# Relative and distance attention: the transposition of P as plain fp32 matmuls with the identity, tiles by twos, position matmuls two heads away from the scores

## The chip, the cores and the metric

The kernel runs on the 8 cores of one Trainium2 chip. Each core computes half of one batch entry (and what that half needs of the whole entry), with no traffic between cores. The metric is the device time of the slowest core in microseconds.

## What is computed

Four layers, each a half feed-forward block, an attention, and the same feed-forward block again, over x of 4 x 512 x 128 in fp32. Two of the four attentions are touched. The first layer's is relative attention with 16 heads of 8 features:

```
q, k, v = heads of xn @ Wq + bq, xn @ Wk + bk, xn @ Wv + bv;   p = heads of pe @ Wp
content = einsum('bihd,bjhd->bhij', q + u_bias, k)
pos = relative_shift(einsum('bihd,jhd->bhij', q + v_bias, p))
attn = softmax((content + pos) * 8 ** -0.5);   out = (attn @ v) @ Wo + bo
```

The last layer's is distance attention, also 16 heads of 8. Its scores are `sim = -(q_row_2 - 2 q k^T + k_col_2) / denom`, that is one factor and one constant per head on q k^T, then softmax, `@ v`, `@ W_proj + b_proj`. Relative attention is computed for all 512 queries, distance attention for the core's own 256. Between them lies a causal attention with 16 heads of 64 (class RotaryAttention), which uses the same code and is not changed.

## The kernel before

The three attentions share one class, LaneCore (line 1142). Its unit of work is a tile: one head, 128 queries, up to 512 keys. Four heads (lanes) with the same queries make a step; relative attention has 16 steps of 4 tiles, distance attention 8, the causal one 64 steps of 2 tiles. A tile i passes through:

- PE `pe_scores` (line 1204): q k^T into one of three PSUM banks. In the two attentions with heads of 8 the operands are split in parts that lie in 32 rows, so head n of lane l sits in rows 32 l to 32 l + 31, and the matmul uses these 32 rows of the array only.
- DVE `dve_least` (line 1217): adds the shifted positions (or the constant), scales, writes to SBUF, and takes the minimum.
- ACT `act_exp` (line 1229), DVE `dve_inverse` (line 1239), POOL scale (line 1194): the softmax.
- PE `pe_turn` (line 1258): the tile P, 128 x 512, is transposed in four pieces of 128 x 128 into one bank of `turns`: two banks (3, 4) in relative attention, three (3, 6, 7) in distance attention, two (3, 6) in the causal one. Before it writes, it waits until the tile that had the bank was copied out.
- `copy`: the transposed tile goes to SBUF, by ACT (line 1270) for odd lanes and by DVE (line 1272) for even ones (causal: by the query block).
- PE `pe_av` (line 1290): once a step, for the step before, the product with V: 16 matmuls of 128 x 32 weights in fp32.

Every engine runs its list in order. With a tile's index i, ACT's list for tile i is: exp of tile i + ahead, copy of tile i if its lane is odd, then the hook. DVE's is: copy of i if even, least of i + ahead, inverse of i + ahead - 1, hook. PE's: the transpositions of `chunk` tiles, then for each of them the scores of i + ahead and the hook; at the end of a step the product with V. `ahead` is 4 in relative and 5 in distance attention, `chunk` is 1 in both and 2 in the causal one.

The hook of relative attention is the position path, five steps ahead. PE multiplies q by p for one head and 128 queries (line 1632, also 32 rows of the array) into bank 6 or 7, ACT copies even ones (line 1622) and DVE odd ones (line 1620) to SBUF, SyncE writes a step of four (1 MB) to a scratch area in DRAM, and reads it back skewed (1.25 MB in two or three transfers). POOL joins the two halves (line 1539) after it has scaled the tiles of a step, and `dve_least` waits for that. Positions exist for steps 0 to 15, so the hook has work in the first 11 of the 16 steps.

Of the kernel before, what the change touches and what calls it, by code (L numbers as in the profile page):

```python
# [31 lines left out]
PAIRS = SHARED + E2 // 2  # L32
LN_EPS = 1e-5
BIG = 1e30
ARENA = 28900
PARTS = (NE + 1) * 4 * HID + 2 * S + 5 * 1024


# [47 lines left out]
class Machine:  # L86


    def __init__(self, ctx, nc, ins, out):
        self.nc, self.ins, self.out = nc, ins, out  # L90
        self.taken = []

        def sb(name, shape, dt=F32):
            return ctx.enter_context(nc.sbuf_tensor(name, shape, dt))

        self.x = sb("x", [P, TB, P])
        self.xn = sb("xn", [P, TB, P])
        self.xn2 = sb("xn2", [P, TB, P])
        self.xt = sb("xt", [P, S])
        self.mats = sb("mats", [P, len(MATS), P])  # L100
        self.cols = sb("cols", [P, len(COLS) + 4 * len(COLS4)])
        self.stacks = sb("stacks", [P, len(STACKS), 4, P])
        self.rows = sb("rows", [1, sum(w for _, w in ROWS)])
        self.mask = sb("mask", [P, 3, NMASK])
        self.own = sb("own", [P, 2])
        self.w2 = sb("w2", [P, 1024])
        self.stats = sb("stats", [P, TB, 6])
        self.mv = sb("mv", [P, TB, 2])
        self.var = sb("var", [P, TB])
        self.rstd = sb("rstd", [P, TB])  # L110
        self.mhalf = sb("mhalf", [P, TB])
        self.small = sb("small", [P, 64])
        self.gates = [sb(f"gate{i}", [P, 64]) for i in range(4)]
        self.arena = sb("arena", [P, ARENA])
        self.parts = sb("parts", [P, PARTS], F32R)
        self.bank = [ctx.enter_context(nc.psum_tensor(f"bank{i}", [P, 512], F32)) for i in range(8)]
        self.loaded = self.sem("consts_loaded")
        self.rest = self.sem("consts_rest")
        self.x_loaded = self.sem("x_loaded")
        self.ln_var = self.sem("ln_var")  # L120
        self.ln_rstd = self.sem("ln_rstd")
        self.ln_norm = self.sem("ln_norm")
        self.ln_turned = self.sem("ln_turned")
        self.ln_out = self.sem("ln_out")
        self.ready = self.sem("mhalf_ready")
        self.cleared = self.sem("cleared")
        self.stored = self.sem("stored")
        self.n_ln = 0
        self.n_norm = 0
        self.n_turn = 0  # L130
# [8 lines left out]
    def carve(self, *shapes, of=None):  # L139
# [10 lines left out]
            at += n  # L150
        assert at <= (ARENA if of is None else PARTS), at
        return out

    def mat(self, name):
        return self.mats[:, MATS.index(name), :]
# [96 lines left out]
class Consts:  # L252
# [25 lines left out]
        eng.wait_ge(m.rest, 16 * len(Consts.REST))  # L278

    def pool(self, eng):  # L280
        eng.memset(self.m.mhalf[:, :], -0.5).then_inc(self.m.ready, 1)
        eng.wait_ge(self.m.ready, 1)

# [858 lines left out]
class LaneCore:  # L1142
# [3 lines left out]
    RING = 8  # L1146

    def __init__(self, m, name, lanes, head, tiles, bufs, q, k, keys, extra, factor, v, rows, share, banks, turns,
                 av, acts, lag, weights, bias, ot, project, ahead, chunk, arrived=None):
        self.m, self.lanes, self.head, self.tiles, self.q, self.k, self.keys = m, lanes, head, tiles, q, k, keys  # L1150
        self.extra, self.factor, self.v, self.rows, self.share, self.arrived = extra, factor, v, rows, share, arrived
        self.lag, self.weights, self.bias, self.ot, self.ahead, self.chunk = lag, weights, bias, ot, ahead, chunk
        self.groups = H // lanes
        self.steps = self.groups * tiles
        self.count = self.steps * lanes
# [93 lines left out]

    def pe_turn(self, eng, i):  # L1250
        s, bank = self.s, self.turns[i % len(self.turns)]
        eng.wait_ge(s.scaled, i + 1)
        if i >= len(self.turns):

            eng.wait_ge(*self.copied(i - len(self.turns)))
        sc = self.slot(self.sc, i)
        for k in range(self.width(i) // P):
            last = eng.transpose(bank[:, k * P:k * P + P], sc[:, k * P:k * P + P], self.m.mat("ident"))  # L1258
        last.then_inc(s.turned, 1)

    def copy(self, eng, i, on_act=False):
# [163 lines left out]
class RelativeAttention:  # L1425
# [11 lines left out]
    def __init__(self, m):  # L1437
# [26 lines left out]
            factor=lambda n: self.FACTOR,  # L1464
            v=lambda n, k: values[:, k, n, :], rows=lambda n: slice(n // 4 * 32, n // 4 * 32 + 32), share=4,
            banks=(0, 1, 2), turns=(3, 4), av=(5,), acts=lambda q, lane: lane % 2 == 1, lag=1,
            weights=[m.mat("ao")], bias="l0_bo", ot=ot, project=0, ahead=4, chunk=1,
            arrived=lambda step: (s.joined, step + 1))
        self.scratch = m.nc.dram_tensor("shift", (2, lanes, (S + 1) * self.PITCH), F32).ap()

# [134 lines left out]
    def pos_copied(self, t):  # L1605

        return (self.s.pos_dve if t % 2 else self.s.pos_act), t // 2 + 1

    def copy_positions(self, eng, t, on_dve=False):
        w, lane = divmod(t, Stack.LANES)  # L1610
        if w >= self.steps or on_dve != (t % 2 == 1):
            return
        s = self.s
        if w >= 2 and lane < 2:

            eng.wait_ge(self.wrote[w % 2], 16 * (w // 2))
        eng.wait_ge(s.pos_ready, t + 1)
# [4 lines left out]
            eng.activation(dst, src, ACT.Copy).then_inc(s.pos_act, 1)  # L1622

    def positions(self, eng, t):
        w, lane = divmod(t, Stack.LANES)
        if w >= self.steps:
            return
        if t >= 2:
# [6 lines left out]
    def pe(self, eng):  # L1635
        m, s = self.m, self.s
        Consts.wait_rest(m, eng)
        eng.wait_ge(s.const, 16)

        def project(name, g, x, banks, ready):  # L1640
            eng.matmul(m.bank[banks[g % len(banks)]][:, :], m.stack(name, g), x, start=True, stop=True).then_inc(ready, 1)
# [164 lines left out]
class DistanceAttention:  # L1806


    def __init__(self, m):
# [21 lines left out]
            factor=lambda n: self.scale[:, n:n + 1],  # L1831
            v=lambda n, k: values[:, k, n, :], rows=lambda n: slice(n // 4 * 32, n // 4 * 32 + 32), share=4,
            banks=(0, 1, 2), turns=(3, 6, 7), av=(4,), acts=lambda q, lane: lane % 2 == 1, lag=1,
            weights=[m.mat("po")], bias="l3_bo", ot=ot, project=5, ahead=5, chunk=1)

    def sync(self, eng):
        m, s = self.m, self.s
# [709 lines left out]
```

## Time and profile before

| | us |
|---|---|
| median of 3 runs (lowest, highest) | 1032.28 (1024.16, 1038.45) |
| the profiled execution | 1025.85 |
| its span on the slowest core, core 3 | 1023.6 |
| spans of the 8 cores | 998.5 to 1023.6 |
| busy on core 3: PE, DVE, ACT, POOL | 841.3, 583.0, 436.6, 325.9 |

The profile shows one execution, and its rows are of core 3 where no other core is named. PE is TensorE's matmuls, PEld its weight loads. TensorE's clock has two levels, and PEclk is the granted clock as a share of the full one (1.0 is 2.4 GHz, 0.5 is 1.2 GHz). The busy time of PE counts each matmul from its start to its modelled end, and overlapping ones once, so a PE that is busy all the time can still be slow: the distance between the starts of two rows of the same kind is what a tile costs.

### The profile page before, as it was taken

Reading aid. Unit: us, or ns where it says so; the run is one execution under the profiler, and the core shown is the slowest. Engines: PE = TensorE matmul, PEld = TensorE weight load, DVE = VectorE, ACT = ScalarE, POOL = GpSimd, SP = SyncE. Lnnn points to the kernel's source line nnn. Section 1 sums busy time; section 2 is a strip of 40 time slices with the busy share of each in tenths; the row PEclk is TensorE's granted clock in tenths of the full one; section 3 lists DMA queues with packets and bytes.
Section 4 is the critical chain, followed back from the end, with each engine's and each line's share of the span. In section 5 each row is a group of like instructions: output and inputs, shape, how many; then the busy total and the mean of one; then the engine's idle time right before and its main releaser. Section 6 shows DMA issues by size and latency. Waiting matters only on the chain. (4 is left out here: it accounts for less than half of the span.)

```text
span 1023.6 us, 13697 instructions; the slowest of 8 cores (998.5 to 1023.6 us)
## 1 busy us (share of the span) xinstructions
PE 841.3 (82%) x4351; PEld 576.7 (56%) x4351; DVE 583.0 (57%) x1505; ACT 436.6 (43%) x980; POOL 325.9 (32%) x400
## 2 busy tenths in 40 slices
PE   4769999795797988885996799779669958878978
PEld 2325555453585335554884576358457737735658
DVE  4445555444443855553547787464578857646554
ACT  2445444341672035553756474310357613226552
POOL 1023334341231723334326573022367500003320
PEclk9555555557797979997997899769589979975579
DMA  8285776800312300003104120100403111100001
GB/s 248 108 252 185 234 229 210 252 12 4 125 40 73 123 0 1 2 2 127 42 1 132 46 85 9 37 1 1 127 22 88 35 64 47 34 0 1 1 23 32
DMA packets 57256, 78.18 MB, mean 76 GB/s; under 512 B 5585, under 2 KB 41441, under 8 KB 56930
## 3 DMA queue, kind: packets, MB, share of 16 engines
q1 hardware_dynamic: 57186, 77.31, 24.2%
q8 instruction: 36, 0.59, 0.2%
q14 instruction: 34, 0.28, 0.1%
HBM read 57.25 MB, written 20.05 MB: 76 GB/s over the span
## 5 line engine op out<-in xcount | busy, mean ns | idle before, releaser
L1229 ACT ACTIVATE arena<-arena,small 128x512 f32<-128x512 f32 (+3 forms) x160 | 105.1, 657 | 202.1 <-DVE small L1217 201.6
L75 PE MATMUL bank<-parts 128*128 128x512 f32 (+1 forms) x354 | 149.8, 423 | 19.6 <-ACT arena L591 8.8
L1258 PE MATMUL bank<-mats,arena 128*128 128x128 f32 x544 | 129.6, 377 | 30.4 <-POOL arena L1194 15.6
L1194 POOL TENSOR_SCALAR arena<-arena,small 128x512 f32<-128x512 f32 (+3 forms) x160 | 99.7, 629 | 163.5 <-DVE small L1239 163.4
L79 PE MATMUL bank<-parts 128*128 128x512 f32 (+1 forms) x354 | 142.0, 401 | 0.0
L76 PE MATMUL bank<-parts 128*128 128x512 f32 (+1 forms) x354 | 141.9, 401 | 0.0
L1258 PEld LDWEIGHTS bank<-mats,arena 128*128 128x128 f32 x544 | 82.3, 188 | 88.1 <-POOL arena L1194 49.2
L1217 DVE CUSTOM_DVE_ANT_0 arena<-bank,arena 128x512 f32<-128x512 f32 (+3 forms) x128 | 75.0, 588 | 72.5 <-PE bank L1204 71.7
L75 PEld LDWEIGHTS bank<-parts 128*128 128x128 f32 x354 | 72.0, 204 | 43.7 <-issue 22.6
L1272 DVE COPY arena<-bank 128x512 f32<-128x512 f32 (+2 forms) x80 | 46.4, 581 | 65.3 <-PE bank L1258 64.1
L79 PEld LDWEIGHTS bank<-parts 128*128 128x128 f32 x354 | 71.7, 203 | 14.8
L76 PEld LDWEIGHTS bank<-parts 128*128 128x128 f32 x354 | 72.2, 204 | 11.7 <-issue 1.0
L1204 PE MATMUL bank<-parts 32*128 32x512 f32 x96 | 69.4, 749 | 5.4 <-DVE parts L1421 3.7
L210 POOL TENSOR_TENSOR rstd<-var,mhalf 128x4 f32<-128x4 f32 (+1 forms) x15 | 14.5, 970 | 181.8 <-DVE var L196 181.8
L877 POOL TENSOR_TENSOR parts<-arena,parts 128x256 fp32r<-128x256 f32 x68 | 52.4, 771 | 51.0 <-ACT parts L869 51.0
L232 PE MATMUL bank<-mats,xn 128*128 128x128 f32 x52 | 14.9, 428 | 62.5 <-DVE xn L201 52.9
L1290 PE MATMUL bank<-arena 128*32 128x128 f32 (+1 forms) x1088 | 66.2, 357 | 0.0
L1290 PEld LDWEIGHTS bank<-arena 128*32 128x32 f32 (+1 forms) x1088 | 47.3, 149 | 26.9 <-issue 24.3
L450 POOL TENSOR_TENSOR parts<-arena,parts 128x256 fp32r<-128x256 f32 (+1 forms) x32 | 34.6, 1097 | 76.7 <-ACT parts L443 76.7
L1113 ACT ACTIVATE arena<-bank 128x512 f32<-128x512 f32 x68 | 40.8, 600 | 39.2 <-PE bank L79 39.1
L591 ACT ACTIVATE arena<-bank,arena 128x512 f32<-128x512 f32 x64 | 42.5, 680 | 26.2 <-PE bank L79 25.9
L1539 POOL TENSOR_TENSOR arena<-arena 128x512 f32<-128x512 f32 x16 | 20.4, 1273 | 102.7 <-DMA arena<-shift 102.7
(305 smaller groups left out, 1536.0 us busy)
## 6 DMA issues: line engine op xcount, KB each, us to landing
shift<-arena SPq DMA_DIRECT2D x16, 1024.0 KB, 5.1
arena<-in_l_w SPq DMA_DIRECT2D x68, 192.0 KB, 2.4
arena<-in_l_w SPq DMA_DIRECT2D x16, 514.0 KB, 5.5
arena<-shift SPq DMA_DIRECT2D x24, 256.0 KB, 7.6
arena<-shift SPq DMA_DIRECT2D x8, 768.0 KB, 7.3
arena<-shift SPq DMA_DIRECT2D x8, 512.0 KB, 8.0
arena<-shift SPq DMA_DIRECT2D x4, 1024.0 KB, 7.7
arena<-in_l_w SPq DMA_DIRECT2D x9, 384.0 KB, 3.1
```

Source lines behind the costliest of these rows:

```text
L75: pe.matmul(out, wh, xh, start=start, stop=False)
L76: pe.matmul(out, wl, xh, start=False, stop=False)
L79: return pe.matmul(out, wh, xl, start=False, stop=stop)
L591: eng.activation(h[:, slot, :], m.bank[2 * which + j][:, :], ACT.Gelu, bias=self.ring[e % self.SLOTS][:, c:c + 1]).then_inc(done, 1)
L877: eng.tensor_tensor(self.wl[:, k, :], self.both(p), self.wh[:, k, :].bitcast(F32), ALU.subtract).then_inc(self.s.w_split, 1)
L1194: eng.tensor_scalar(sc, sc, self.at(self.rc, i), 1.0, ALU.mult, ALU.mult).then_inc(s.scaled, 1)
L1204: eng.matmul(self.banks[i % len(self.banks)][:, 0:self.width(i)], self.q(self.head(group, lane), q), self.k(self.head(group, lane), q), st ...
L1217: eng.tensor_tensor_reduce(self.slot(self.sc, i), self.banks[i % len(self.banks)][:, 0:self.width(i)], self.extra(n, q), self.factor(n), 3 ...
L1229: eng.activation(sc, sc, ACT.Exp, scale=-1.0, bias=self.at(self.stats, i), accum_out=self.at(self.sums, i)).then_inc(s.exp, 1)
L1258: last = eng.transpose(bank[:, k * P:k * P + P], sc[:, k * P:k * P + P], self.m.mat("ident"))
L1272: eng.tensor_copy(dst, src).then_inc(s.copied_dve, 1)
L1290: ins = eng.matmul(self.bank_of(j)[self.rows(n), q * P:q * P + P], self.v(n, k), pt[:, k * P:k * P + P], start=first and k == 0, stop=last ...
```

## The change

Four edits:

1. Relative and distance attention get `busy=1`: the four 128 x 128 pieces of a tile are transposed by plain fp32 matmuls (the piece as weights, the identity as the moving operand) instead of PE's transpose.
2. Both get `chunk=2`, as the causal attention has: two tiles are transposed, then the scores (and positions) of two tiles follow.
3. In `pe_turn` the wait for the copy of the bank's last tile stands ahead of the wait for the scaled tile.
4. The four position matmuls of a step take the lanes in the order 2, 3, 0, 1, so that the position matmul behind the scores of lane l is of lane l + 2 (mod 4), in other rows of the array. Everything that counts positions follows.

A buffer `idle`, a helper `keep_busy` that nothing calls, a memset and a wait for it are added, and the arena is 900 columns smaller.

```diff
@@ pe_turn
         s, bank = self.s, self.turns[i % len(self.turns)]
+        if i >= len(self.turns):
+
+            eng.wait_ge(*self.copied(i - len(self.turns)))
         eng.wait_ge(s.scaled, i + 1)
-        if i >= len(self.turns):
-
-            eng.wait_ge(*self.copied(i - len(self.turns)))
         sc = self.slot(self.sc, i)
         for k in range(self.width(i) // P):
-            last = eng.transpose(bank[:, k * P:k * P + P], sc[:, k * P:k * P + P], self.m.mat("ident"))
+            dst, src = bank[:, k * P:k * P + P], sc[:, k * P:k * P + P]
+            if self.busy:
+                last = eng.matmul(dst, src, self.m.mat("ident"), start=True, stop=True)
+            else:
+                last = eng.transpose(dst, src, self.m.mat("ident"))
@@ RelativeAttention
-            weights=[m.mat("ao")], bias="l0_bo", ot=ot, project=0, ahead=4, chunk=1,
+            weights=[m.mat("ao")], bias="l0_bo", ot=ot, project=0, ahead=4, chunk=2, busy=1,
+    def lane_of(self, t):
+
+        return (t + Stack.LANES // 2) % Stack.LANES
+
     def copy_positions(self, eng, t, on_dve=False):
-        w, lane = divmod(t, Stack.LANES)
+        w, lane = t // Stack.LANES, self.lane_of(t)
...
-        if w >= 2 and lane < 2:
+        if w >= 2 and t % Stack.LANES < 2:
...
     def positions(self, eng, t):
-        w, lane = divmod(t, Stack.LANES)
+        w, lane = t // Stack.LANES, self.lane_of(t)
@@ DistanceAttention
-            weights=[m.mat("po")], bias="l3_bo", ot=ot, project=5, ahead=5, chunk=1)
+            weights=[m.mat("po")], bias="l3_bo", ot=ot, project=5, ahead=5, chunk=2, busy=1)
```

PE's list in relative attention, two tiles of the kernel before. L1258 is the transposition of a tile (first piece, then the other three), L1204 the scores, L1632 a position matmul; the bank is what is written, `scaled` is POOL's scale, `copied_dve` and `copied_act` the copy that frees the bank, `least` DVE's.

```order
L1258 MATMUL bank3<-mats,arena 128x128 [waits l0c_copied_dve,l0c_scaled]
L1258 MATMUL bank3<-mats,arena 128x128 x3
L1204 MATMUL bank0<-parts 128x512 [waits l0c_least]
L1632 MATMUL bank6<-parts 128x512 [waits l0a_pos_act]
L1258 MATMUL bank4<-mats,arena 128x128 [waits l0c_copied_act,l0c_scaled]
L1258 MATMUL bank4<-mats,arena 128x128 x3
L1204 MATMUL bank1<-parts 128x512 [waits l0c_least]
L1632 MATMUL bank7<-parts 128x512 [waits l0a_pos_dve]
```

The same place now (L1267 is the transposition, L1211 the scores, L1647 the positions):

```order
L1267 MATMUL bank3<-mats,arena 128x128 [waits l0c_scaled,l0c_copied_dve]
L1267 MATMUL bank3<-mats,arena 128x128 x3
L1267 MATMUL bank4<-mats,arena 128x128 [waits l0c_scaled,l0c_copied_act]
L1267 MATMUL bank4<-mats,arena 128x128 x3
L1211 MATMUL bank0<-parts 128x512 [waits l0c_least]
L1647 MATMUL bank6<-parts 128x512 [waits l0a_pos_act]
L1211 MATMUL bank1<-parts 128x512 [waits l0c_least]
L1647 MATMUL bank7<-parts 128x512 [waits l0a_pos_dve]
```

Both tiles' scores now stand behind the second tile's transposition, and with it behind the wait for ACT's copy. The order of the kernel's program on ACT is the same before and after; of the new kernel, a pair of tiles in relative attention (L1236 exp, L1637 copy of positions, L1281 copy of the transposed odd tile):

```order
L1281 ACTIVATE arena<-bank4 128x512 [waits l0c_av_ready,l0c_turned]
L1236 ACTIVATE arena,small<-arena,small 128x512 [waits l0c_inverse,l0c_least]
L1637 ACTIVATE arena<-bank6 128x512 [waits l0a_pos_ready]
L1236 ACTIVATE arena,small<-arena,small 128x512 [waits l0c_inverse,l0c_least]
```

The copy that frees bank 4 stands behind two exps and a position copy, as before; what moved is when PE issues the scores that those exps wait for. PE's list in distance attention, three tiles of the kernel before:

```order
L1258 MATMUL bank3<-mats,arena 128x128 x4
L1204 MATMUL bank2<-parts 128x512
L1258 MATMUL bank6<-mats,arena 128x128 x4
L1204 MATMUL bank0<-parts 128x512
L1258 MATMUL bank7<-mats,arena 128x128 x4
```

And now, the same tiles:

```order
L1267 MATMUL bank3<-mats,arena 128x128 x4
L1267 MATMUL bank6<-mats,arena 128x128 x4
L1211 MATMUL bank2<-parts 128x512
L1211 MATMUL bank0<-parts 128x512
L1267 MATMUL bank7<-mats,arena 128x128 x4
```

Here a bank of `turns` comes up again after three tiles, not two, and the scores of two lanes stand side by side.

## Rows read from the trace of the kernel before

**Rows 1.** Spans and granted clock of the cores, two of eight.

```profile
core 1: 1017.2 us, clock 0.805
core 3: 1023.6 us, clock 0.790
```

**Rows 2.** L1258: count, ns min/median/max, first and last start: relative attention, core 3, then core 1.

```profile
L1258 PE MATMUL bank<-mats,arena x256: 272/421/477, 71.0 to 233.6; 128*128 128x128 f32 x128
...
L1258 PE MATMUL bank<-mats,arena x256: 272/421/476, 68.5 to 235.1; 128*128 128x128 f32 x128
```

**Rows 3.** The same in distance attention, core 3, then core 1.

```profile
L1258 PE MATMUL bank<-mats,arena x128: 272/421/476, 926.0 to 980.5; 128*128 128x128 f32 x128
...
L1258 PE MATMUL bank<-mats,arena x128: 272/273/476, 931.6 to 975.2; 128*128 128x128 f32 x128
```

**Rows 4.** Windows, core 3: busy us and count by engine, PEclk, DMA share, GB/s.

```profile
56.00:71.00 15.00, 6.48 (x11) 2.14 (x11) 7.00 (x18) 5.88 (x12) 3.29 (x4) 0.55 1.00 326
71.00:233.60 162.60, 151.66 (x808) 89.76 (x808) 81.23 (x235) 74.64 (x173) 60.31 (x77) 0.53 0.59 180
326.90:330.40 3.50, 3.50 (x5) 1.35 (x4) 0.14 (x1) 0.00 (x0) 0.00 (x0) 0.50 0.31 80
388.60:465.10 76.50, 66.28 (x543) 41.34 (x542) 41.91 (x181) 40.33 (x127) 28.38 (x52) 1.00 0.00 1
```

**Rows 5.** Timeline of relative attention at half clock: start, us, instruction.

```profile
149.80 1.11 PE L1258 MATMUL bank<-mats,arena 128*128 128x128 f32 x4
...
150.84 0.79 PE L1204 MATMUL bank<-parts 32*128 32x512 f32 x1
...
151.67 0.69 DVE L1217 CUSTOM_DVE_ANT_0 arena<-bank,arena 128x512 f32<-128x512 f32 x1
151.99 1.11 PE L1258 MATMUL bank<-mats,arena 128*128 128x128 f32 x4
...
154.18 1.94 PE L1290 MATMUL bank<-arena 128*32 128x128 f32 x32
...
156.05 1.12 PE L1258 MATMUL bank<-mats,arena 128*128 128x128 f32 x4
```

**Rows 6.** Timeline of relative attention at full clock.

```profile
137.07 0.49 PE L1204 MATMUL bank<-parts 32*128 32x512 f32 x1
...
137.60 0.69 DVE L1217 CUSTOM_DVE_ANT_0 arena<-bank,arena 128x512 f32<-128x512 f32 x1 [0.36 <-PE bank L1204]
...
137.92 0.58 ACT L1622 ACTIVATE arena<-bank 128x512 f32<-128x512 f32 x1
...
138.39 0.71 ACT L1229 ACTIVATE arena<-arena,small 128x512 f32<-128x512 f32 x1
...
139.10 0.58 ACT L1270 ACTIVATE arena<-bank 128x512 f32<-128x512 f32 x1
...
139.83 1.08 PE L1258 MATMUL bank<-mats,arena 128*128 128x128 f32 x4 [0.78 <-ACT arena L1270]
```

**Rows 7.** Timeline of the causal attention at full clock, two banks, chunk 2.

```profile
434.64 0.30 PE L1258 MATMUL bank<-mats,arena 128*128 128x128 f32 x1 [0.79 <-ACT arena L1270]
```

**Rows 8.** Timeline of distance attention at full clock.

```profile
969.77 0.66 PE L1258 MATMUL bank<-mats,arena 128*128 128x128 f32 x4
970.36 0.50 PE L1204 MATMUL bank<-parts 32*128 32x512 f32 x1
970.79 0.66 PE L1258 MATMUL bank<-mats,arena 128*128 128x128 f32 x4
...
972.81 1.08 PE L1290 MATMUL bank<-arena 128*32 128x128 f32 x32
```

**Rows 9.** Timeline: the first scores of relative attention, three lanes.

```profile
63.85 0.80 PE L1204 MATMUL bank<-parts 32*128 32x512 f32 x3 [1.94 <-DVE parts L1421]
```

**Rows 10.** Timeline, full clock: four plain fp32 matmuls of 128 x 128, two records each.

```profile
248.90 1.16 PE L345 MATMUL bank<-mats,arena 128*128 128x128 f32 x8
```

**Rows 11.** Waits in relative attention, 71 to 242 us: total, times, longest.

```profile
POOL arena L1539 <- DMA arena<-shift: 58.8, 12, 8.8
```

More of the change, by code:

```diff
@@ L34 @@
 BIG = 1e30
-ARENA = 28900
+ARENA = 28000
 PARTS = (NE + 1) * 4 * HID + 2 * S + 5 * 1024
@@ L115, in __init__ @@
         self.parts = sb("parts", [P, PARTS], F32R)
+        self.idle = sb("idle", [P, S], F32R)
         self.bank = [ctx.enter_context(nc.psum_tensor(f"bank{i}", [P, 512], F32)) for i in range(8)]
@@ L152, in carve, with keep_busy @@
         return out
+    def keep_busy(self, pe, bank, n):
+        for _ in range(n):
+            pe.matmul(bank[:, :], self.idle[:, 0:P], self.idle[:, :], start=True, stop=True)
     def mat(self, name):
@@ L280, in pool @@
     def pool(self, eng):
+        eng.memset(self.m.idle[:, :].bitcast(F32), 0.0)
         eng.memset(self.m.mhalf[:, :], -0.5).then_inc(self.m.ready, 1)
@@ L1148, in __init__ @@
     def __init__(self, m, name, lanes, head, tiles, bufs, q, k, keys, extra, factor, v, rows, share, banks, turns,
-                 av, acts, lag, weights, bias, ot, project, ahead, chunk, arrived=None):
+                 av, acts, lag, weights, bias, ot, project, ahead, chunk, busy=0, arrived=None):
         self.m, self.lanes, self.head, self.tiles, self.q, self.k, self.keys = m, lanes, head, tiles, q, k, keys
         self.extra, self.factor, self.v, self.rows, self.share, self.arrived = extra, factor, v, rows, share, arrived
-        self.lag, self.weights, self.bias, self.ot, self.ahead, self.chunk = lag, weights, bias, ot, ahead, chunk
+        self.lag, self.weights, self.bias, self.ot, self.ahead, self.chunk, self.busy = lag, weights, bias, ot, ahead, chunk, busy
         self.groups = H // lanes
@@ L1251, in pe_turn @@
         s, bank = self.s, self.turns[i % len(self.turns)]
-        eng.wait_ge(s.scaled, i + 1)
         if i >= len(self.turns):
             eng.wait_ge(*self.copied(i - len(self.turns)))
+        eng.wait_ge(s.scaled, i + 1)
         sc = self.slot(self.sc, i)
         for k in range(self.width(i) // P):
-            last = eng.transpose(bank[:, k * P:k * P + P], sc[:, k * P:k * P + P], self.m.mat("ident"))
+            dst, src = bank[:, k * P:k * P + P], sc[:, k * P:k * P + P]
[3 more added lines that the diff above has]
+                last = eng.transpose(dst, src, self.m.mat("ident"))
         last.then_inc(s.turned, 1)
@@ L1638, in pe @@
         eng.wait_ge(s.const, 16)
+        eng.wait_ge(m.ready, 1)
         def project(name, g, x, banks, ready):
```

## The prediction

> **What bounds the kernel now.** I read the cores first: core 3 is the slowest, core 1 close behind [rows 1]. Then the instances of L1258, the transposition of P. On core 3 it runs from 71.0 to 233.6 us in relative attention, 162.6 us [rows 2], and from 926.0 to 980.5 in distance attention, 54.5 us [rows 3]: together a fifth of the span, and all that the change touches. The windows then show what bounds these stretches [rows 4]: PE is busy 151.66 of 162.60 us, DVE 81.23, ACT 74.64, POOL 60.31, and the clock is 0.53, so PE works nearly all the time at half speed. The causal attention runs the same class at 1.00 with PE busy 66.28 of 76.50.
>
> The timeline gives the price of a tile. At half clock a tile of relative attention takes 151.99 - 149.80 = 2.19 us and the product with V 156.05 - 154.18 = 1.87 us a step [rows 5], so two tiles with their half of V take 4.38 + 0.93 = 5.31 us. A tile without positions has only the scores behind the transposition. I take 1.77 us for it: 1.04 us from the transposition to the scores [rows 5], and then 0.73, an estimate between the 0.43 at full clock [rows 8] and twice that. Its pair is 4.46. The 22 pairs with positions and the 10 without give 116.8 + 44.6 = 161.4 us, of which some 8 lie outside the first and last start of L1258 (the last two products with V, the last pairs without scores). Against 162.6 measured, about 9 us are stalls. Their cause is in the waits: POOL waits 58.8 us, 12 times, up to 8.8, for the skewed positions from DRAM [rows 11], and most of it is hidden.
>
> **The plain matmul.** A transposition of 128 x 128 is one record: 256 for 64 tiles [rows 2]. A plain fp32 matmul of that size is two: eight records for four matmuls take 1.16 us at full clock [rows 10], where four transpositions take 0.66 [rows 8]. So a tile costs 0.50 us more at full clock, and at half clock twice the 0.43 to 0.50, 0.85 to 1.0; I take 0.85. If nothing else changed it would cost 64 x 0.85 + 32 x 0.85 = 82 us at half clock. It pays only if the clock rises, or where PE waits anyway.
>
> **Tiles by twos, and the lanes of the positions.** Scores of different lanes use different rows of the array and run together: three take 0.80 us [rows 9], where one at half clock takes 0.79 [rows 5]. In the new order two scores and two position matmuls of four different lanes stand side by side. I take all four at the price of one, 0.73 us at half clock behind the transposition instead of 1.15 (151.99 - 150.84) a tile [rows 5]. The bound on the other side is that they overlap in nothing, 2 x 1.15 a pair. PE's own work in a pair is then, at half clock, 1.04 + 3 x 0.85 + 0.73 + 0.93 = 5.25 us, and at full clock 0.59 + 3 x 0.50 + 0.43 + 0.5 = 3.0 (0.59 and 0.43 from [rows 8], half of the 1.08 of V from the same). So at half clock PE alone would be where it was.
>
> But PE's work doesn't set the pace of relative attention any more. There are two banks for transposed tiles, and the copy that frees the odd tile's bank is ACT's, behind the exps of both tiles that PE scores after this pair, and a position copy. Before, the scores of the even tile stood ahead of the odd tile's transposition, so ACT had done the first exp by then. Now the chain from one odd tile's transposition to the next goes: transposition to scores 0.59 + 0.50 = 1.09 [rows 8, 10]; scores to least 0.53; least to exp 0.79; that exp 0.71; position copy to the second exp 0.47; that exp 0.71; copy to the transposition it frees 0.73 [rows 6]. The sum is 5.03 us a pair at full clock. At half clock the two first terms are 1.04 + 0.85 = 1.89 and 151.67 - 150.84 = 0.83 [rows 5], the rest is the same 3.41: 6.13. The wait exists before, in small: 0.78 us at 139.83 [rows 6], and 0.79 us in the causal attention, which has two banks and tiles by twos [rows 7]. The product with V and the even tile's transposition (1.0 + 1.1 us) fit in the 3.9 us between the scores and the end of the chain. Without positions the chain loses the 0.47: 4.56, and at half clock 5.66, or 6.1 where V stands between; 5.8 on average.
>
> Relative attention between the first and last L1258 is then, at full clock throughout, 22 x 5.03 + 10 x 4.56 = 156.3, less 6 at the ends, 150 us; at half clock 22 x 6.13 + 10 x 5.8 = 192.9, less 8, 185 us. Which clock? The work of PE in a pair is 3.0 of 5.03 us at full and 5.25 of 6.13 at half. Before, PE was busy nearly throughout and its clock was 0.53 on average [rows 4]; but most of what it did there used a quarter of the rows or was a single-record transposition. No row shows this mix. The causal attention kept full clock with PE idle an eighth of the time [rows 4]; the new loop idles two fifths of it. I expect it to rise soon, since at half clock PE is dense with full-array work, and to fall back again in the idle pieces. I take two thirds of the time at full clock, nearer to the causal row than to the row of before: 1 / (0.667 / 150 + 0.333 / 185) = 160 us. Stalls on DMA: a step becomes little shorter (10.0 to 10.6 us), and POOL's scale has more than 1 us of slack in the pair behind V; I keep 4 of the 9 us. The term is 164 us, against 162.6 on core 3 and 166.6 on core 1 [rows 2].
>
> **Distance attention** has three banks, so the chain above spans two pairs and asks for only some 2.7 us each; PE sets the pace. At full clock a pair is 0.59 + 3 x 0.46 + 0.43 = 2.4 us (0.46 as the middle of 0.43 and 0.50, 12 more records), and V is 1.0 a step [rows 8]: 5.8 a step, 46 for eight, less 3.5 at the ends. Here PE is never idle, and I expect full clock after a few us: a dense stretch of plain matmuls in another stage stood at 0.50 for its first 3.5 us [rows 4], and little more is needed if PE stays busy. 5 us at half clock cost 2.5. Together 45 us, for every core. Core 3 had 54.5, core 1 only 43.6, since its clock rose earlier [rows 3]. So the slowest core gains 9.5 us, and core 1 loses 1.4.
>
> **The rest.** The wait order inside `pe_turn` costs nothing, as both must be met. The memset on POOL and PE's wait for it lie in the first microseconds under the loading of the constants. The smaller arena moves nothing.
>
> **The sum.** Core 3: 1023.6 + 1.4 - 9.5 = 1015.5. Core 1: 1017.2 - 2.6 + 1.4 = 1016.0. The slowest core goes from 1023.6 to about 1016, 7.6 us less. The execution took 1025.85, 2.25 above its span, and the median of the runs is 1032.28; the difference carried over gives 1032.28 - 7.6 = 1024.7, and I say 1024.
>
> **Rivals.**
>
> *Full clock throughout.* If the plain matmuls keep the clock up for good, relative attention takes 150 + 4 = 154 us: core 3 1005.5, core 1 1006. That is 17.6 less, 1015. For it speaks that a pair has twice the full-array records; against it the idle 2 us in every pair. The Trainium skill (TensorE: Matmul & The Clock Gate, PE-mode transpose) says that transpose-mode doesn't count as busy for the clock, by which the change would turn a stretch without countable work into one with it, and this rival would be the likeliest. The trace agrees only in part: core 1's distance attention and the causal one ran at full clock with transposes as the largest part of their work.
>
> *The chain isn't there*, because engines overlap more than the rows say, or ACT's copies come sooner. Then the next bound is DMA and DVE: 2.36 MB a step at the 326 GB/s of a full stretch [rows 4] are 7.2 us, so 11 x 7.2 + 5 x 5.8 = 108 us and 4 of stalls, 50 less than before: 963 + 9 = 972. Against it stand [rows 6, 7], which show the wait itself.
>
> *Slower: relative attention stays at half clock.* The place is the same chain, at 6.13 us a pair: 185 + 4 = 189 us, 22 to 26 more. Core 3 is 1040.5, core 1 1041, 17 more, 1050. It decides if less than a third of the time is at full clock; with none in distance attention either (16 x 4.3 + 6 x 1.87 = 80 us) it is 25 + 26 more, 1076. Against it: at half clock PE has 5.25 us of work in 6.13, nearly all in the full array.
>
> *The change doesn't do what it says*: the four matmuls of different lanes don't run together. At full clock they still fit in the slack of the chain in relative attention; in distance attention a pair costs 0.4 more, 6 us: 1028.
>
> **Chances.** The forecast (with its last variant) 0.55, full clock throughout 0.2, the chain not binding 0.1, half clock 0.15. The range leaves out the chain that isn't there, and the worst of half clock: 995 to 1050. A difference of 2%, about what a measurement of this kernel can tell from no change, is 20.6 us: below 1011.6 lie the third rival and nearly half of full clock throughout, with some of the forecast's spread, 0.26; above 1052.9 half of the slow rival and a little more, 0.14; between them 0.6.
>
> **What would show it.** Right: in relative attention L1267 waits for ACT's L1281 once a pair, odd tiles' transpositions start about 5 us apart, PE is busy clearly less than the 0.93 of before, with a clock between 0.7 and 0.95; distance attention takes 44 to 46 us on all cores at full clock. Wrong: a pair in 4 us or less (the chain), a clock near 0.5 or at 1.0 in relative attention (the share), the four matmuls starting one behind the other (the lanes), or a distance attention above 48 us.

## The result, and the profile after

The changed kernel takes 1043.05 us (median of 20 runs) against 1030.25 us for the kernel before (20 runs): ratio 1.0146, 95% interval 1.0114 to 1.0179. It is slower, by less than 2%. The forecast was 1024 us, 8 less than before; the sign was wrong. The ratios here and below leave out slow executions, but the profiles of the experiments e9 and e10 fell on such ones, so where their stage times and their ratios disagree, the ratios count.

The cores of the changed kernel, three of eight:

```profile
core 0: 1038.2 us, clock 0.850
...
core 3: 1027.2 us, clock 0.850
core 4: 1015.4 us, clock 0.853
```

The clock rose from 0.790 to 0.850 on core 3 [rows 1] and the time did not fall. The transposition's line (now L1267), first and last start, core 3, relative and then distance attention:

```profile
L1267 PE MATMUL bank<-mats,arena x512: 274/275/582, 69.5 to 246.4; 128*128 128x128 f32 x171
...
L1267 PE MATMUL bank<-mats,arena x256: 275/275/579, 940.3 to 986.2; 128*128 128x128 f32 x128
```

Relative attention takes 176.9 us here, 162.6 before [rows 2], and distance attention 45.9, 54.5 before [rows 3]. On core 0, the slowest, relative attention takes 185.4. Over the eight cores the means are, from the first to the last start of the transposition:

| kernel | span | relative | distance |
|---|---|---|---|
| before | 1011.9 | 160.5 (153.1 to 166.6) | 48.2 (43.3 to 54.5) |
| after | 1026.8 | 178.8 (171.6 to 185.6) | 45.9 (45.5 to 46.4) |

So 18.3 us are lost in the one stage and 2.3 won in the other; the rest is 1.0 shorter, which makes the 15.0 of the span. The same two stretches as windows of core 3 (busy us and count of PE, PEld, DVE, ACT, POOL; clock, DMA share, GB/s):

```profile
69.50:246.40 176.90, 125.71 (x1063) 101.55 (x1064) 79.88 (x235) 71.48 (x173) 60.40 (x77) 0.80 0.58 168
940.30:986.20 45.90, 45.40 (x475) 38.80 (x475) 34.15 (x104) 30.51 (x75) 21.40 (x31) 0.95 0.01 2
```

In relative attention PE was busy 151.66 of 162.60 us at clock 0.53 [rows 4]; now it is busy 125.71 of 176.90 at 0.80. PE got its clock, its work takes less time, and it waits 51 us. No engine is near its limit, and the DMA share is 0.58: the stage is bound by waits. What waits for what (total, times, longest), 71 to 242 us, after and then, in the last line, before:

```profile
POOL arena L1550 <- DMA arena<-shift: 52.5, 11, 5.8
...
PE bank L1267 <- ACT arena L1281: 34.3, 20, 2.2
...
PE bank L1267 <- POOL arena L1201: 16.2, 9, 3.4
...
PE bank L1258 <- POOL arena L1194: 12.6, 5, 4.7
```

POOL's wait for the skewed positions is shorter in sum than the 58.8 us before [rows 11], but PE now waits longer behind it, 16.2 us at POOL's scale (L1201), beside the forecast wait for ACT's copy (L1281). It did so before too: of the 12.6 us, 4.7 lie ahead of the first transposition and 7.8 within the stage. Over the eight cores this wait of PE within the stage is 8.3 us on average before (4.0 to 13.9) and 18.6 after (13.0 to 27.5, the most on core 0). Timeline of one step (start, us, instruction; L1637 is ACT's position copy, L1514 SyncE's write to DRAM and L1538 the first of the two or three transfers of a read):

```profile
153.40 0.36 SPq L1514 DMA_DIRECT2D shift<-arena  x1
...
153.87 0.43 SPq L1538 DMA_DIRECT2D arena<-shift  x1
...
156.83 1.16 PE L1267 MATMUL bank<-mats,arena 128*128 128x128 f32 x8
...
157.66 0.72 ACT L1236 ACTIVATE arena<-arena,small 128x512 f32<-128x512 f32 x1 [3.40 <-DVE small L1224]
...
158.38 0.58 ACT L1637 ACTIVATE arena<-bank 128x512 f32<-128x512 f32 x1
...
158.86 0.71 ACT L1236 ACTIVATE arena<-arena,small 128x512 f32<-128x512 f32 x1
...
159.57 0.58 ACT L1281 ACTIVATE arena<-bank 128x512 f32<-128x512 f32 x1
...
160.20 1.16 PE L1267 MATMUL bank<-mats,arena 128*128 128x128 f32 x8 [2.22 <-ACT arena L1281]
...
161.29 0.49 PE L1211 MATMUL bank<-parts 32*128 32x512 f32 x1
...
161.29 0.49 PE L1647 MATMUL bank<-parts 32*128 32x512 f32 x1
...
161.30 0.50 PE L1211 MATMUL bank<-parts 32*128 32x512 f32 x1
...
161.30 0.50 PE L1647 MATMUL bank<-parts 32*128 32x512 f32 x1
...
163.99 1.26 POOL L1550 TENSOR_TENSOR arena<-arena 128x512 f32<-128x512 f32 x1 [5.50 <-DMA arena<-shift]
164.18 0.36 SPq L1514 DMA_DIRECT2D shift<-arena  x1
...
165.23 2.02 POOL L1201 TENSOR_SCALAR arena<-arena,small 128x512 f32<-128x512 f32 x3
...
166.06 3.56 PE L1267 MATMUL bank<-mats,arena 128*128 128x128 f32 x16 [3.25 <-POOL arena L1201]
...
173.41 2.07 PE L1267 MATMUL bank<-mats,arena 128*128 128x128 f32 x8 [2.22 <-ACT arena L1281]
...
178.61 0.36 SPq L1514 DMA_DIRECT2D shift<-arena  x1
...
179.07 2.13 SPq L1538 DMA_DIRECT2D arena<-shift  x1
```

Two things are to be seen. The chain over ACT's copy is there as forecast: PE ends at 157.99, waits 2.22 us and starts the step's last tile at 160.20, when ACT has done two exps and a position copy; the four matmuls of four lanes start together. And there is a second circle. The read at 153.87 lands so late that POOL's join starts at 163.99, 10.1 us after its issue; the scale of the next step's tiles stands behind the join on POOL, and the first transposition of that step starts at 166.06. That step's last tile starts at 173.41, its position matmuls stand behind it, and their copies release the write of a later step at 178.61. On SyncE's list the next read but one stands behind that write (L1538 at 179.07). So every read starts a circle of two steps, from SyncE's issue over the transfer, POOL, PE and the copies back to SyncE's issue:

| from, to | after, core 3 | before, core 3 |
|---|---|---|
| write issued, read issued | 0.47 | 0.46 |
| read issued, join | 10.12 | 8.77 |
| join, first tile | 2.07 | 2.20 |
| first tile, last tile of the step | 7.35 | 6.58 |
| last tile, write | 5.20 | 3.27 |
| two steps | 25.21 | 21.28 |

(Other turns in the stage took 21.3 to 25.9 us; over ten steps it is 11.9 a step.) Of the 3.93 us between the columns, 1.35 lie in the transfer, from the read's issue to the join; why it took longer is not shown. The column of before comes from rows of core 3's timeline:

```profile
155.26 0.36 SPq L1503 DMA_DIRECT2D shift<-arena  x1
155.72 0.44 SPq L1527 DMA_DIRECT2D arena<-shift  x1
...
164.49 1.28 POOL L1539 TENSOR_TENSOR arena<-arena 128x512 f32<-128x512 f32 x1 [5.01 <-DMA arena<-shift]
165.75 2.03 POOL L1194 TENSOR_SCALAR arena<-arena,small 128x512 f32<-128x512 f32 x3
...
166.69 1.12 PE L1258 MATMUL bank<-mats,arena 128*128 128x128 f32 x4
...
173.27 1.11 PE L1258 MATMUL bank<-mats,arena 128*128 128x128 f32 x4
...
176.54 0.36 SPq L1503 DMA_DIRECT2D shift<-arena  x1
```

In this turn PE does not wait: its own work takes 2 x 10.64 us and sets the period. But the circle has hardly any room. From the start of POOL's scale to the transposition it releases it is 0.94 us here (165.75 to 166.69), and 0.83 us where PE does wait for it (165.23 to 166.06 after): 0.1 us to spare. In four other places of the stage PE did wait at POOL's scale, up to 4.7 us; with the positions a step further ahead (e7, below) no such wait is left on core 3. So the kernel before stood at the edge of the circle and partly over it.

### The profile page after: what moved, and what is told of

The parts are those of the page before. It is cut to its first block and busy times, and to the rows that moved or that the text cites. A ratio compares the mean times of both kernels' runs of the same rounds, so it can differ in the third digit from the quotient of the medians.

```text
span 1038.2 us, 14466 instructions; the slowest of 8 cores (1015.4 to 1038.2 us)
## 1 busy us (share of the span) xinstructions
PE 799.8 (77%) x4735; PEld 590.2 (57%) x4735; DVE 582.1 (56%) x1505; ACT 431.9 (42%) x980; POOL 326.9 (31%) x401
## 5 line engine op out<-in xcount | busy, mean ns | idle before, releaser
L1236 ACT ACTIVATE arena<-arena,small 128x512 f32<-128x512 f32 (+3 forms) x160 | 104.6, 654 | 217.0 <-DVE small L1224 216.5
L1267 PE MATMUL bank<-mats,arena 128*128 128x128 f32 x768 | 125.1, 322 | 69.2 <-POOL arena L1201 35.1
L75 PE MATMUL bank<-parts 128*128 128x512 f32 (+1 forms) x354 | 149.5, 422 | 22.8 <-ACT arena L598 9.6
L1267 PEld LDWEIGHTS bank<-mats,arena 128*128 128x128 f32 x768 | 111.3, 227 | 87.3 <-issue 39.8
L1201 POOL TENSOR_SCALAR arena<-arena,small 128x512 f32<-128x512 f32 (+3 forms) x160 | 99.8, 628 | 172.4 <-DVE small L1246 172.3
L1301 PE MATMUL bank<-arena 128*32 128x128 f32 (+1 forms) x1088 | 55.1, 302 | 0.0
L598 ACT ACTIVATE arena<-bank,arena 128x512 f32<-128x512 f32 x64 | 42.5, 679 | 25.9 <-PE bank L79 25.6
L1301 PEld LDWEIGHTS bank<-arena 128*32 128x32 f32 (+1 forms) x1088 | 40.0, 127 | 19.4 <-issue 17.9
L966 DVE TENSOR_TENSOR arena<-arena,bank 128x512 f32<-128x512 f32 x52 | 35.7, 687 | 20.6 <-PE bank L79 20.6
```

The source lines that it names most:

```text
L75: pe.matmul(out, wh, xh, start=start, stop=False)
L598: eng.activation(h[:, slot, :], m.bank[2 * which + j][:, :], ACT.Gelu, bias=self.ring[e % self.SLOTS][:, c:c + 1]).then_inc(done, 1)
L1201: eng.tensor_scalar(sc, sc, self.at(self.rc, i), 1.0, ALU.mult, ALU.mult).then_inc(s.scaled, 1)
L1236: eng.activation(sc, sc, ACT.Exp, scale=-1.0, bias=self.at(self.stats, i), accum_out=self.at(self.sums, i)).then_inc(s.exp, 1)
L1267: last = eng.matmul(dst, src, self.m.mat("ident"), start=True, stop=True)
L1301: ins = eng.matmul(self.bank_of(j)[self.rows(n), q * P:q * P + P], self.v(n, k), pt[:, k * P:k * P + P], start=first and k == 0, stop=last ...
```

## Experiments

Each kernel is timed against the kernel before on the same chip. Stage times are means over the eight cores of one execution each, as in the table above; how far they vary by themselves is seen where the code is the same: relative attention took 160.5 us before and 165.8 in e3, distance attention 48.2 before and 45.8 in e7. So differences of a few us between them say little. The reordered wait in `pe_turn` and the memset stay in all kernels but e7; e3, which has them with the relative attention of before, is not told apart from the kernel before (0.9980).

**One part at a time.** e1 keeps plain matmuls only, e2 keeps tiles by twos only, e9 is the changed kernel with transposes (twos and the lanes), e3 has the changed distance attention and the relative attention of before.

```diff
 e1: chunk=1, busy=1 in both;  return t % Stack.LANES
 e2: chunk=2, busy=0 in both;  return t % Stack.LANES
 e9: chunk=2, busy=0 in both;  lanes as changed
 e3: relative chunk=1, busy=0, return t % Stack.LANES;  distance as changed
```

> Plain matmuls in both attentions, but one tile at a time and the positions in the old lane order. Theory A (the time went into a loop through DRAM: position copies of a step end, 1 MB written, 1.25 MB read back, POOL joins, the even tile behind it is scaled; two steps can't be shorter than read issue to join 9 us + join to transposition 2 + first to last tile of a step + last tile to write 3.3): the four tiles of a step take about 6 us from first to last, so a step takes some 10.3 us and relative attention 150 to 160 us from the first to the last transposition (before 160.5 on average over the cores, changed kernel 178.8). Theory B (the time went into the longer chain over ACT's copy alone, and DMA only adds a few us): the chain is 3.9 to 4.3 us a pair at full clock, so 8.3 us a step and 130 to 140 us. If plain matmuls keep the clock low, both fail: 3.04 us a tile, over 200 us.

> Tiles by twos in both attentions, with PE's transposes and the old lane order. The chain over ACT's copy is 5.3 us a pair at half clock and 4.5 at full clock. Theory A: the chain makes the step longer from first to last tile, the loop through DRAM needs 10.6 us or more a step, relative attention takes 165 to 175 us: slower than before although no work is added. Theory B: 10.6 us a step from the chain at half clock, about 160 to 165 us, with hardly a wait for DMA in PE's path. If the two banks did not matter (rival of both), PE's work of 3.6 us a pair would give 120 us.

> The changed kernel with PE's transposes instead of plain matmuls in both attentions: tiles by twos and positions two lanes from the scores stay. The difference to the changed kernel is the price of the plain matmuls alone, to e2 the worth of the lanes. Theory A: in relative attention the loop through DRAM is fed by the time from a step's first tile to its last, which plain matmuls lengthen by 0.9 us a tile they stand before: 160 to 168 us (e2 163.4, changed kernel 178.8). Distance attention 37 to 39 us (e2 37.8, changed kernel 45.9). The whole 12 to 20 us less than the changed kernel. Rival: plain matmuls pay in relative attention by the clock they bring (0.80 against 0.59), and this kernel takes 180 us there.

> Relative attention as before, distance attention changed. Every core's distance attention should take 45 to 46 us from first to last transposition, as in the changed kernel, against 43.4 to 54.5 before; relative attention 160 us as before. The whole: 2 to 8 us less than before on the slowest core, so within 1% below it. Were the loss in the distance part, this kernel would be slower than before.

| kernel | us | ratio, 95% | relative | distance |
|---|---|---|---|---|
| e1 plain only | 1077.00 | 1.0465 [1.0411, 1.0520] | 195.6 | 65.0 |
| e2 twos only | 1020.56 | 0.9880 [0.9776, 0.9983] | 163.4 | 37.8 |
| e9 twos and lanes | 1021.59 | 0.9898 [0.9805, 0.9990] | 164.1 | 38.0 |
| e3 distance only | 1030.36 | 0.9980 [0.9932, 1.0029] | 165.8 | 45.9 |

The plain matmuls are what costs: with the rest of the change kept, they take relative attention from 164.1 to 178.8 us and distance attention from 38.0 to 45.9, 22.6 us together, and the ratio from 0.9898 to 1.0146. Tiles by twos alone win the 10 us of distance attention, and leave relative attention about where it was: 163.4 us in e2, below the 165 to 175 that the circle was expected to ask for, though PE waited 16.1 us at POOL's scale on core 3 there. My expectation for e1, 150 to 160 us by the clock rising, missed widely. Its window and two neighbouring tiles on core 3:

```profile
64.90:264.80 199.90, 185.51 (x1063) 137.31 (x1064) 80.57 (x235) 74.64 (x173) 60.54 (x77) 0.62 0.53 148
```

```profile
106.43 2.08 PE L1267 MATMUL bank<-mats,arena 128*128 128x128 f32 x8
...
109.59 2.08 PE L1267 MATMUL bank<-mats,arena 128*128 128x128 f32 x8
```

PE is busy 93% of the stretch with plain matmuls in every tile, and the clock is 0.62; a tile takes 3.16 us, against 2.19 [rows 5]. Nor does the order alone bring the clock; this is the window of e9, core 3, with twos, lanes and transposes:

```profile
70.00:239.50 169.50, 103.26 (x808) 68.84 (x808) 79.54 (x235) 71.25 (x173) 60.41 (x77) 0.59 0.67 175
```

Twos, lanes and plain matmuls together have 0.80. e9's stages came out as expected, 160 to 168 us and 37 to 39.

In e3 distance attention took its 45 to 46 us. Relative attention has the old code there, yet core 0 takes 181.4 us and core 2 160.0 (two of its windows, core 0 and then core 2):

```profile
69.70:251.10 181.40, 150.19 (x807) 89.08 (x808) 81.14 (x235) 74.52 (x173) 60.40 (x77) 0.52 0.66 164
...
69.30:229.30 160.00, 145.69 (x808) 86.20 (x808) 81.05 (x235) 74.63 (x173) 60.46 (x77) 0.55 0.62 186
```

Both moved 29.8 MB (164 GB/s x 181.4 us, 186 x 160.0), but core 0's DMA engines were busy 0.66 x 181.4 = 120 us with it and core 2's 99. Slower transfers go with a longer stage in the unchanged code too, which fits a kernel at the edge of the circle.

**Which of the two waits?** e4 lets the positions run six steps ahead, not five, which opens the circle through DRAM by a step. e5 puts ACT's copy of the odd tile ahead of the first exp, which shortens the chain. e6 does both. e7 is e4's edit on the kernel before.

```diff
 e4, e6, e7:
-    EARLY = 5
+    EARLY = 6
 e5, e6 (first attention only; in ACT's list, for each tile):
+            if self.first:
+                self.copy(eng, i, on_act=True)
...
-            self.copy(eng, i, on_act=True)
+            if not self.first:
+                self.copy(eng, i, on_act=True)
```

> The changed kernel, with positions six steps ahead instead of five: the read of a step is issued one step earlier, all work is the same. Theory A: the loop through DRAM gets a whole step of slack, PE no longer waits behind POOL's join, and relative attention takes only what the chain asks for, 5.0 us a pair with positions and 4.5 without: 150 to 160 us instead of 178.8, the whole some 20 us less than the changed kernel. Theory B, or DMA throughput (2.36 MB a step at 326 GB/s are 7.2 us) or contention as the cause: no more than 5 us less.

> The changed kernel; in relative attention alone ACT copies the transposed odd tile before the exp of tile i + 4, not behind it. Work and banks are the same. If the chain over ACT's copy sets the distance from one odd tile to the next (4.9 us in the changed kernel), this distance falls to 3.3 to 3.6 us, what DVE's list and PE's work ask for. Theory A (loop through DRAM): a step falls by less than two such savings, since two steps still need read to join 9 to 10 us, join to transposition 2, first to last tile 4, last tile to write 3.5: 9.3 us a step and 140 to 150 us for relative attention (changed kernel 178.8). If the chain is not the cause, nothing moves: 175 to 180.

> As e5, with positions six steps ahead as in e4, so that neither the chain over ACT's copy nor the loop through DRAM is left. What remains is DVE's list with its waits (3.2 us a pair), PE (2.9 us at full clock) and DMA throughput (7.2 us a step): 11 steps of 7.2 and 5 of 6, 110 to 125 us. If both effects were one and the same, it would be no better than e4's 156 or e5.

> The kernel before, with positions six steps ahead. Theory A says that the kernel before stood at the edge of the same loop through DRAM (10.45 us a step asked for, 10.64 from PE's work at half clock), with stalls of 8 us or so on an average core and more on cores whose DMA is slow: relative attention 153 to 156 us on all cores (before 160.5 on average, 181 on the slowest core of e3), the whole 5 to 15 us less than before. If PE alone bounds it, nothing changes.

| kernel | us | ratio, 95% | relative |
|---|---|---|---|
| e4 after, six ahead | 1017.21 | 0.9883 [0.9823, 0.9943] | 156.0 (154.8 to 157.3) |
| e5 after, copy first | 1024.74 | 1.0005 [0.9972, 1.0037] | 169.0 (160.8 to 176.7) |
| e6 both | 994.36 | 0.9701 [0.9603, 0.9800] | 130.5 (127.5 to 135.7) |
| e7 before, six ahead | 1019.87 | 0.9939 [0.9895, 0.9983] | 147.6 (144.5 to 152.9) |

e4 came out inside its 150 to 160: opening the circle gives the changed kernel 22.8 us, and the kernel before 12.9 (e7, below its 153 to 156; its steps at half clock are 10.64 us, PE's own time). Of PE's wait at POOL's scale, 18.6 and 8.3 us, 0.4 and 0.2 are left. This also splits the loss: of the 18.3 us, 9.9 are the circle's, and 8.4 stay when it is open in both (156.0 against 147.6), within the spread that one execution each leaves. PE's wait for ACT's copy is 35 us a core in the changed kernel and 4 before. Window and timeline of e4, core 3:

```profile
72.70:229.70 157.00, 114.50 (x1059) 92.69 (x1060) 78.81 (x236) 71.70 (x175) 60.49 (x77) 0.86 0.74 185
```

```profile
121.94 1.27 POOL L1550 TENSOR_TENSOR arena<-arena 128x512 f32<-128x512 f32 x1
...
123.69 1.16 PE L1267 MATMUL bank<-mats,arena 128*128 128x128 f32 x8 [2.21 <-ACT arena L1281]
```

POOL's join no longer waits here (in the whole stage 5.4 us, in two waits); PE waits 40.3 us for ACT's copy and 2.2 for POOL's scale. e5 expected 140 to 150 and missed: the two tiles it brings together, 105.99 and 108.66 on core 3, are 2.67 us apart and no longer 3.37, but the step doesn't follow, since the circle (22.6 to 24.5 us per two steps) holds it; most steps alternate between 9.6 and 13 to 15 us. Only e6 has both gains, 48.3 us, more than 22.8 + 9.8: whichever limit is left hides the other. Its 130.5 is above my 110 to 125; its steps take 7.4 to 9.2 us on core 3, and PE still waits 23.7 us for ACT's copy.

**What closes the circle?** e10 lets POOL do the join after the second tile of a step, not the fourth, for the step after. e12 exchanges two things in SyncE's list alone: the read of step w - 2 ahead of the write of step w.

```diff
 e10:
-            if hook and lane == self.lanes - 1:
+            if hook and lane == 1:
...
-        self.core.pool(eng, lambda step: self.join(eng, step + 2))
+        self.core.pool(eng, lambda step: self.join(eng, step + 1))
 e12:
-            if w < self.steps:
-                self.write(eng, w)
             if w >= 2:
                 self.shift(eng, w - 2)
+            if w < self.steps:
+                self.write(eng, w)
```

> The changed kernel; POOL joins the positions of step s + 2 behind the second tile of step s + 1, not behind the last of step s. No transfer and no work changes. If PE's wait at the first tile of a step is the place of the join in POOL's list (the scale of two tiles that have their data waits behind it), the first two tiles no longer wait for DRAM; what waits is the least of a step's first tile, and the loop of two steps falls from 23.7 to some 20 us: relative attention 150 to 165 us instead of 178.8. If instead the data are simply late, it stays at 175 to 180.

> The changed kernel with one edit: on SyncE's queue the skewed read of step w - 2 stands ahead of the position write of step w, not behind it. The amount moved, the buffers, the lists of the other engines and the number of steps that the positions run ahead stay as they are. Theory A (the loop through DRAM is closed by this queue order: a read that needs only the write before waits behind a write that needs the last tile of the step): the read is issued up to 7 us earlier, POOL no longer waits for it in relative attention, the chain over ACT's copy alone sets the step (9.1 to 9.9 us), relative attention takes 154 to 159 us as with the positions six steps ahead, against 178.8, and the ratio is 0.985 to 0.993. Theory B (it was the duration of the transfers, or the room that six steps ahead gave to the writes): POOL's wait stays and relative attention takes 168 to 180 us, ratio above 1.00. Distance attention stays at 45.9 us in both.

e10: 1019.23 us, 0.9875 [0.9824, 0.9925], relative attention 169.7 (156.8 to 176.0), between its two expectations. The wait moved inside the step and stayed: on core 3 five steps have 4.3 to 7.3 us between the starts of their second and third tiles, where 1.5 is the least. The ratio says more was won than the stage shows; how much is left open.

e12: 1012.63 us, 0.9826 [0.9746, 0.9905], relative attention 156.5 (154.4 to 158.2), distance 45.9: theory A. By the kernel's waits a read needs the write of its own step and, but for every fourth read, that of the step after. It never needs the one after that, which stood ahead of it in the list. Core 3's window and timeline:

```profile
63.00:217.50 154.50, 112.57 (x1063) 90.86 (x1064) 79.91 (x238) 72.60 (x177) 60.51 (x77) 0.88 0.67 201
```

```profile
146.93 0.36 SPq L1514 DMA_DIRECT2D shift<-arena  x1
147.39 0.45 SPq L1538 DMA_DIRECT2D arena<-shift  x1
...
151.11 1.27 POOL L1550 TENSOR_TENSOR arena<-arena 128x512 f32<-128x512 f32 x1
...
152.86 1.16 PE L1267 MATMUL bank<-mats,arena 128*128 128x128 f32 x8 [2.21 <-ACT arena L1281]
...
156.85 0.36 SPq L1514 DMA_DIRECT2D shift<-arena  x1
...
162.62 0.36 SPq L1538 DMA_DIRECT2D arena<-shift  x1
...
170.69 1.27 POOL L1550 TENSOR_TENSOR arena<-arena 128x512 f32<-128x512 f32 x1
```

The transfers, their sizes and the distance of five steps are as in the changed kernel; only a read that needed nothing of the write ahead of it no longer queues behind it. The read at 147.39 is a fourth one and follows its write at once. The read at 162.62 needs the write issued at 156.85, and is issued when that has landed; its join starts at 170.69 without a wait. The ratio is a little better than A had it, since relative attention also starts earlier (64.2 us against 67.8; with the positions six ahead, in e4, it starts at 72.6). With the exchange, the reads were also faster (most are no longer issued right behind a write): on core 3 the second transfer of a read (L1539) landed 5.6 us after its issue in the median, against 8.0 in the changed kernel. But e4 gained as much with 9.7 us there. So the circle was closed by the order of one queue; the duration of the transfers makes it long, but alone is not the cause.

**Without plain matmuls.** e8 is e6 with transposes in both attentions; e11 is e8 with the positions' old lanes.

```diff
 e8:  e6, and busy=0 in both
 e11: e8, and
-        return (t + Stack.LANES // 2) % Stack.LANES
+        return t % Stack.LANES
```

> As e6, but with PE's transposes again in both attentions: tiles by twos, positions two lanes from the scores, six steps ahead, ACT's copy first. Distance attention as in e2, 37 to 39 us against 45.9 with plain matmuls. Relative attention: PE's work in a pair is 2.6 us less at full and half clock together (3.6 us at half clock, 2.1 at full), so it is DVE's 3.2 to 3.6 us a pair whatever the clock: 110 to 130 us. If the plain matmuls are what makes tiles by twos fast, relative attention is clearly slower than in e6.

> As e8, with the positions in the old lane order, so that scores and positions of one lane share rows of the array and run one behind the other. If the lanes matter, a pair gets 0.7 us (full clock) to 1.2 us (half) more on PE, on the way from one odd tile to the next: relative attention 130 to 140 us against e8's 121. If DVE and ACT set the pace whatever PE does: 121 to 124.

e8: 975.74 us, 0.9552 [0.9443, 0.9661], relative attention 121.2 (118.9 to 124.5), distance 37.4. It has the shortest time of the study, and both stages lie where they were expected. e11: 983.82 us, 0.9534 [0.9442, 0.9626], relative attention 128.8, between its two expectations, distance 38.2. By the stage the lanes are worth 7.6 us; by the ratios the two kernels are not told apart. Windows of e8, relative attention on core 3 and distance attention on core 5:

```profile
71.00:195.50 124.50, 91.82 (x804) 61.67 (x804) 79.01 (x236) 71.61 (x175) 60.66 (x77) 0.71 0.77 232
...
880.20:916.10 35.90, 30.63 (x347) 22.46 (x347) 32.00 (x104) 30.36 (x75) 21.43 (x31) 0.95 0.01 2
```

With both waits shortened, PE still idles a quarter of relative attention at clock 0.71. The plain matmuls raise the clock there to 0.96 (e6, core 3), and the stage is 9.3 us slower all the same. e8 with e12's order was not tried.

## Why the prediction was wrong

**Right by the trace.** A tile's eight records take 1.16 us at full clock, 2.07 or 2.08 at half. The four matmuls of four lanes start within 0.01 us. The chain over ACT's copy exists at its price: 5.03 us a pair forecast, and 4.9 between the last tiles of two pairs where nothing else waits (1.52 + 3.37). The clock "two thirds of the time at full", which is 0.83, was 0.77 to 0.82. Distance attention was to take 45 us on every core and takes 45.5 to 46.4. The formula from chain and clock holds as well: with the circle opened (e4, e12) the clock is 0.85 to 0.89, about 0.73 of the time at full, and 1 / (0.73 / 150 + 0.27 / 185) = 158 us stands against 156.0 and 156.5 measured.

**The step that failed** is "Stalls on DMA: a step becomes little shorter (10.0 to 10.6 us), and POOL's scale has more than 1 us of slack in the pair behind V; I keep 4 of the 9 us. The term is 164 us". Measured are 176.9 on core 3 and 185.4 on core 0, and the stalls kept at 4 us cost 22.8 (e4) or 22.3 (e12). Before, the same opening gives 12.9 (e7), where the sum had 9. The slack of more than 1 us was 0.1 in the turn read. I had taken the landing of the positions as given from outside and asked how much slack it had. But the read's issue hangs on the same steps: last tile, position matmul and copy, write, read, landing, join, scale, first tile, last tile, two steps on. Two edits lengthened this circle. Tiles by twos put the position matmuls of a pair, and its last transposition, behind ACT's copy; the plain matmuls put 0.5 to 1.0 us on each tile that stands on it. It had next to no slack to take them: a turn of 21.28 us before, set by PE's own work, became one of 21.3 to 25.9. e4 and e12 open it in two different ways; both end below the 160.5 us of before. They do not end below 147.6, where the kernel before stands with its own circle open: 8.4 us of the 18.3 remain. For them the longer chain over ACT's copy is the likely cause, not shown by a run of its own; the forecast had 160 us by the chain without stalls, against 153.6 before.

**The rivals.** Full clock throughout did not come. That the chain isn't there was refuted by its wait. Half clock throughout gave a time near the measured one (1050) by a mechanism that was not at work: the clock was 0.80. The range reached up to 1050 for this rival's sake, so it is luck that the measured 1043 lies in it. That the four matmuls of different lanes don't run together was refuted by their starts. The slowdown came from a wait that stood in [rows 11] with 58.8 us and was put aside as mostly hidden.

The Trainium skill (TensorE: Matmul & The Clock Gate, PE-mode transpose) says that transpose-mode doesn't count as PE-busy the same way for the clock. The traces agree in part. In one and the same order relative attention had 0.59 with transposes (e9, core 3) and 0.80 with plain matmuls. But distance attention with transposes (e8) ran at 0.84 to 0.95 on the eight cores; on core 5, at 0.95, transposes were 18.77 of PE's 30.63 busy us. What the scores and the product with V did for the clock there is not separated. Core 1's distance attention, which the prediction calls one at full clock, had 0.80 over its whole length before; the causal one did have 1.00 [rows 4].

## What to carry to other kernels

When a long wait is "mostly hidden", follow its releaser back: if the transfer's issue stands, over a queue or two, behind the work that waits for it, the stage has a period of its own, and each microsecond added on that circle is added to the time. Compare that period with the busiest engine's before a change; where the two are nearly equal, most turns show no wait, and the few that do (7.8 us in four waits here) are the sign. And a higher clock is worth nothing by itself: price the extra records against what the engine idles anyway, and first look for the transfers that queue behind something they don't need.

## What was unexpected of the hardware

A dense list of plain fp32 matmuls did not hold full clock: PE busy 185.51 of 199.90 us at 0.62 (e1), whereas with more idle time in the changed order it was 0.80, and 0.96 in e6. From the issue of a read to the join that waited for its 1.25 MB it took 8.3 to 12.2 us in the turns read on core 3 (before and after), with all eight cores at it. The same code on two cores of one execution took 181.4 and 160.0 us (e3).
